# Stack rows at every sixth partition, modulation rows made once on four partitions, and input loads moved ahead of the stack copies

### Which function is being tuned?

```python
mod = (_silu(L0_c) @ L0_wmod).reshape(4, 6, 1, -1)
sa, ca, ga, sb, cb, gb = (mod[:, i] for i in range(6))
ga = (2 * (ga >= 0) - 1) * jnp.maximum(jnp.abs(ga), 0.25)
gb = (2 * (gb >= 0) - 1) * jnp.maximum(jnp.abs(gb), 0.25)
h = _layernorm(x) * (1 + ca) + sa
x = x + ga * attention0(h)       # 16 heads of 16, causal, linear position bias
h = _layernorm(x) * (1 + cb) + sb
x = x + gb * ffn0(h)             # silu(h Wg) * (h Wu) through 1024, then Wd
...                              # layer 1 in the same form: windowed attention
...                              # of 8 heads of 128, then routed experts
```

### What was edited?

Three things. The stack's rows are reordered, so that part r of dimension d lies at partition 6d + r rather than 16r + d; each copy then writes to every sixth partition. The loads of x for batch elements 1 to 3 and of the three FFN weights are issued ahead of the first stack copies. The modulation rows are made by 3 jobs, for four batch elements at once on four partitions, guarded there, written to DRAM, and read back broadcast to 128 partitions (gates of layer 0 at once, the others later, where they were read back already). Beside these, the bias rows of ones are written by VectorE at the program's start (as f32 words whose bits are two bf16 ones) and no longer by GpSimd, and the 32 maxima of group 0 are computed in one run. The list of semaphores is left out.

```diff
@@ -33,9 +33,14 @@
 Q_PARTS = [0, 0, 1, 1, 0, 2]
 K_PARTS = [0, 1, 0, 1, 2, 0]
 BIAS_ROW = 16 * len(Q_PARTS)
+STRIDE = len(Q_PARTS)
 MAX_ROW = BIAS_ROW + 3
 STACK = MAX_ROW + 3
+TWO_ONES = 1.0 + 0x3F80 / 2.0 ** 23
 QT_ORDER = (3, 1, 0, 2)
@@ -56,7 +61,7 @@
             ident_d, identb_d, maskq_d, maskk_d, maskw_d, before_d, kaug_d, thr_d, iota_d, incl_d, w8_d, out_d):
     rows_d = nc.dram_tensor("routed_rows", (SLOTS * P, E), F32).ap()
     yrows_d = nc.dram_tensor("routed_out", (SLOTS * P, E), F32).ap()
-    mod_rows_d = nc.dram_tensor("mod_rows_kept", (1, 16 * E), F32).ap()
+    mod_rows_d = nc.dram_tensor("mod_rows_kept", (1, 24 * E), F32).ap()
     h_kept_d = nc.dram_tensor("h_kept", ((B - 1) * P, NT * E), F32).ap()
     with ExitStack() as ctx:
@@ -122,6 +127,7 @@
         qst = ar(o, 4096).bitcast(BF16).rearrange("p (h n) -> p h n", h=H0); o += 4096
         kst = ar(o, 4096).bitcast(BF16).rearrange("p (h n) -> p h n", h=H0); o += 4096
         parts = ar(o, 3072).bitcast(BF16).rearrange("p (i a n) -> p i a n", i=4, a=3); o += 3072
+        q_ones = ar(0, 4096)[BIAS_ROW:MAX_ROW]
         resid = ar(o, 2048).rearrange("p (i n) -> p i n", i=4); o += 2048
         vaug = ar(o, 2048).rearrange("p (t h c) -> p t h c", t=NT, h=H0); o += 2048
         probs = ar(o, 8 * KM).rearrange("p (h n) -> p h n", h=8); o += 8 * KM
@@ -140,9 +146,10 @@
         wmod = [ar(15360 + 3072 * i, 3072).rearrange("p (c n) -> p c n", c=KE) for i in range(2)]
-        sc_bc = ar(21504, 2048).rearrange("p (l c b n) -> p l c b n", l=2, c=KE, b=B)
-        guard = [oTs[:, 0, :], oTs[:, 1, :]], [ctx0[:, 0:2, :].rearrange("p t e -> p (t e)"),
-                                               ctx0[:, 2:4, :].rearrange("p t e -> p (t e)")]
+        mod_rows = ar(21504, 1536).rearrange("p (g n) -> p g n", g=3)[0:B]
+        half_sign = [oTs[0:B, 0, :], oTs[0:B, 1, :]]
+        size = [ctx0[0:B, 2 * i:2 * i + 2, :].rearrange("p t e -> p (t e)") for i in range(2)]
         gT = ar(15360, 4096).rearrange("p (f n) -> p f n", f=8)
@@ -309,7 +316,7 @@
                     g, st, pt = i // 2, (qst, kst)[i % 2], (Q_PARTS, K_PARTS)[i % 2]
                     sp.wait_ge(s["a_p3"], 4 * b + i + 1)
                     for r, part in enumerate(pt):
-                        sp.dma_start(st[16 * r:16 * r + 16, HG * g:HG * g + HG, :], parts[:, i, part, :])\
+                        sp.dma_start(st[r:r + STRIDE * (D0 - 1) + 1:STRIDE, HG * g:HG * g + HG, :], parts[:, i, part, :])\
                             .then_inc(s[f"a_stack{g}"], 16)
             def max_rows(b, g):
@@ -318,17 +325,21 @@
                     sp.dma_start(qst[MAX_ROW + a:MAX_ROW + a + 1, HG * g:HG * g + HG, :],
                                  mparts[0:32, g, a, :]).then_inc(s[f"a_mrow{g}"], 16)
-            stack(0)
             for b in range(1, B):
                 sp.dma_start(x_all[:, b * NT * E:(b + 1) * NT * E].rearrange("p (t e) -> p t e", e=E),
                              x_rows[:, b]).then_inc(s["in_x"], 16)
             sp.dma_start(wgate, chunks(wgate_d)).then_inc(s["in_ffn"], 16)
             sp.dma_start(wup, chunks(wup_d)).then_inc(s["in_ffn"], 16)
             sp.dma_start(wdown, chunks(wdown_d)).then_inc(s["in_ffn"], 16)
-            sp.wait_ge(s["bc_sb"], 4)
-            sp.wait_ge(s["bc_sb2"], 4)
-            sp.dma_start(mod_rows_d, gates_flat[0:1, 8 * E:24 * E]).then_inc(s["rows_kept"], 16)
+            stack(0)
+            sp.wait_ge(s["rows_sb"], 4)
+            for g in range(3):
+                sp.dma_start(mod_rows_d[0:1, 8 * g * E:8 * (g + 1) * E].rearrange("o (b n) -> (o b) n", b=B),
+                             mod_rows[:, g, :]).then_inc(s["rows_kept"], 16)
+            sp.wait_ge(s["rows_kept"], 16 * 3)
+            sp.dma_start(gates_flat[:, 0:8 * E], mod_rows_d[0:1, 0:8 * E].to_broadcast([P, 8 * E]))\
+                .then_inc(s["g0_in"], 16)
             max_rows(0, 0)
             for dst, src in ((wg1[:, :, :], chunks(wg1_d)), (negbg[0:H1, :], bg_d), (qscale[:, :], qs_d),
                              (kscale[:, :], ks_d), (router[:, :, :], chunks(router_d))):
@@ -350,8 +361,7 @@
             sp.dma_start(w1_raw[:, :, INNER:], chunks(wkv1_d)).then_inc(s["in_w1"], 16)
             sp.dma_start(wo1, chunks(wo1_d)).then_inc(s["in_w1"], 16)
             sp.wait_ge(s["b_u"], 8 * B)
-            sp.wait_ge(s["rows_kept"], 16)
-            sp.dma_start(gates_flat[:, 8 * E:24 * E], mod_rows_d.to_broadcast([P, 16 * E]))\
+            sp.dma_start(gates_flat[:, 8 * E:24 * E], mod_rows_d[0:1, 8 * E:24 * E].to_broadcast([P, 16 * E]))\
                 .then_inc(s["rows_kept"], 16)
             sp.wait_ge(s["b_x"], 1 + TILES)
@@ -411,10 +421,8 @@
             ln_pool(0)
             pool.wait_ge(s["ln_rstd"], 1)
-            gp.memset(qst[BIAS_ROW:MAX_ROW], 1.0).then_inc(s["preset"], 1)
+            gp.memset(vaug[:, :, :, D0:32], 0.0).then_inc(s["preset"], 1)
             pool.wait_ge(s["preset"], 1)
-            gp.memset(vaug[:, :, :, D0:32], 0.0).then_inc(s["preset"], 1)
-            pool.wait_ge(s["preset"], 2)
             gp.memset(vaug[:, :, :, D0:D0 + 1], 1.0).then_inc(s["preset"], 1)
             def third_parts(b, ln=None):
@@ -579,28 +587,18 @@
             for i in range(4):
                 qk_part(0, i, 0)
                 qk_part(0, i, 1)
-            for u in range(B):
-                act.wait_ge(s["bc_ps"], u + 1)
-                row, g = SC1 + 2 * u, ps[:, 2 + u % 2, :]
-                ac.copy(gates_bc[:, row, :], g[:, 0:E])
-                ac.activation(gates_bc[:, row + 1, :], g[:, E:2 * E], ACT.Copy, bias=1.0).then_inc(s["bc_sb2"], 1)
-            def gate_size(u):
-                act.wait_ge(s["bc_ps"], B + u + 1)
-                if u >= 2:
-                    act.wait_ge(s["bc_sb"], u - 1)
-                ac.activation(guard[u % 2][1], ps[:, 2 + u % 2, :], ACT.Abs, scale=0.5).then_inc(s["size_ready"], 1)
-            for u in range(6):
-                gate_size(u)
+            for u in range(2):
+                act.wait_ge(s["rows_ps"], u + 1)
+                ac.activation(size[u], ps[0:B, u, :], ACT.Abs, scale=0.5).then_inc(s["size_ready"], 1)
+            act.wait_ge(s["rows_ps"], 3)
+            ac.copy(mod_rows[:, 2, 0:E], ps[0:B, 2, 0:E]).then_inc(s["rows_sb"], 1)
+            ac.activation(mod_rows[:, 2, E:2 * E], ps[0:B, 2, E:2 * E], ACT.Copy, bias=1.0)\
+                .then_inc(s["rows_sb"], 1)
             act.wait_ge(s["in_ffn"], 48)
-            act.wait_ge(s["rows_kept"], 16)
             for raw, high, low in w0_pieces:
                 ac.copy(high, raw).then_inc(s["w_high"], 1)
             max_parts(0, 0)
-            gate_size(6)
-            gate_size(7)
+            act.wait_ge(s["rows_kept"], 16 * 3)
             act.wait_ge(s["modT_done"], 6)
             with act.Fori(0, B - 1) as b:
                 a_core(b, True)
@@ -802,6 +800,7 @@
                 dve.sem_inc(s[k + "_x"], 1)
             dve.sem_inc(s["d_kept"], 16)
             dve.sem_inc(s["d_lc"], 1)
+            v.memset(q_ones, TWO_ONES).then_inc(s["q_ones"], 1)
             dve.wait_ge(s["in_x0"], 16)
             ln_stats(0, 0)
             ln_apply(0, 0)
@@ -817,21 +816,14 @@
             dve.wait_ge(s["modT_ps"], 1)
             mod_out(0, 0)
-            v.tensor_copy(sc_bc.rearrange("p l c b n -> p (l c b) n"),
-                          scT[:, :, :, :].rearrange("p l c b -> p (l c b)").unsqueeze(2).to_broadcast([P, 16, P]))\
-                .then_inc(s["scbc_done"], 1)
             def gate_rows(u):
-                row = G1 + 2 * u if u < B else G0 + 2 * (u - B)
-                half_sign, size = guard[u % 2]
-                g = ps[:, 2 + u % 2, :]
                 dve.wait_ge(s["size_ready"], u + 1)
-                v.tensor_scalar(half_sign, g, 0.0, 0.5, ALU.is_ge, ALU.subtract).then_inc(s["guard_v"], 1)
-                dve.wait_ge(s["guard_v"], u + 1)
-                v.scalar_tensor_tensor(out=gates_bc[:, row:row + 2, :].rearrange("p k e -> p (k e)"), in0=size,
-                                       scalar=0.125, in1=half_sign, op0=ALU.max, op1=ALU.mult)\
-                    .then_inc(s["bc_sb"], 1)
+                v.tensor_scalar(half_sign[u], ps[0:B, u, :], 0.0, 0.5, ALU.is_ge, ALU.subtract)\
+                    .then_inc(s["signs_done"], 1)
+                dve.wait_ge(s["signs_done"], u + 1)
+                v.scalar_tensor_tensor(out=mod_rows[:, u, :], in0=size[u], scalar=0.125, in1=half_sign[u],
+                                       op0=ALU.max, op1=ALU.mult).then_inc(s["rows_sb"], 1)
@@ -898,23 +890,20 @@
                 resid_of(0, i)
             for i in range(2):
                 v_out(0, i)
+            for u in range(2):
+                gate_rows(u)
+            dve.wait_ge(s["modT_ps"], 3)
+            mod_out(0, 6)
+            mod_out(1, 0)
+            head_maxima(0, 0, (0, 1, 4, 5), 0, 32)
+            max_resid(0, 0)
             dve.wait_ge(s["in_wo0"], 32)
-            for u in range(8):
```

(68 more changed lines are left out.)

### What does the profiler show before the change?

The page is one execution under the profiler, slowest core; times in us unless marked ns, Lnnn a source line. Parts: engine busy times, 40 slices in busy tenths (PEclk is TensorE's granted clock), DMA queues, the critical chain, the costliest instruction groups (busy, mean ns, idle before and its releaser), DMA issues.

```text
span 1188.5 us, 16234 instructions
## 1 busy us (share of the span) xinstructions
PE 1052.2 (89%) x5747; PEld 746.0 (63%) x5748; DVE 602.0 (51%) x1273; ACT 379.6 (32%) x683; POOL 164.9 (14%) x147
## 2 busy tenths in 40 slices
PE   4988899889888986989899999999999999999990
PEld 3754566456655653757787787877778665566660
DVE  4466555466636553345665564665556344222234
ACT  2235412531352133334433533543353121111110
POOL 4022200020011000002102201300310005000015
PEclk9969999989998999889999999999999999999995
DMA  5950720090009001220000000000030562111104
GB/s 181 166 170 30 80 28 2 1 105 1 1 10 97 1 2 46 97 80 1 1 2 1 18 0 0 0 18 0 0 124 1 189 236 71 31 49 44 44 28 149
DMA packets 44803, 62.44 MB, mean 53 GB/s; under 512 B 7159, under 2 KB 37751, under 8 KB 44375
## 3 DMA queue, kind: packets, MB, share of 16 engines
q1 hardware_dynamic: 42126, 54.73, 20.0%
q0 software_dynamic: 2640, 7.21, 1.9%
HBM read 37.33 MB, written 11.81 MB: 41 GB/s over the span
## 4 chain that ended last, share of the span: by engine, by line
PE 70%; DVE 16%; ACT 7%; issue 4%; POOL 1%; DMA 1%; DVEq 0%; POOLq 0%; ACTq 0%; SPq 0%
PE ps L1230 13%; PE ps L1506 8%; PE ps L1243 7%; PE ps L1666 7%; PE ps L1579 5%; PE ps L1301 3%; PE ps L1683 3%; PE ps L1571 3%; DVE arena L860 3%; PE ps L1320 3%; PE ps L1271 2%; ACT arena L667 2%; DVE xhat L759 2%; PE ps L1344 2%; DVE ssq L972 2%
## 5 line engine op out<-in xcount | busy, mean ns | idle before, releaser
L860 DVE TENSOR_REDUCE arena<-ps 128x1 f32<-128x512 f32 (+3 forms) x256 | 119.9, 489 | 51.8 <-PE ps L1303 45.8
L1506 PE MATMUL ps<-arena_parts,gates_bc_parts 128*128 128x512 f32 x384 | 109.9, 408 | 4.3 <-DVE arena L981 3.7
L557 ACT ACTIVATE arena<-ps 128x1280 f32<-128x1280 f32 x64 | 77.5, 1236 | 97.4 <-PE ps L1346 97.4
L1301 PE MATMUL ps<-arena 99*128 99x512 bf16 (+3 forms) x256 | 82.3, 331 | 15.9 <-DVE arena L860 12.6
L764 DVE SCALAR_TENSOR_TENSOR utmp<-ps,gates_bc 128x256 f32<-128x256 f32 x64 | 27.0, 422 | 133.4 <-PE ps L1579 72.2
L1230 PE MATMUL ps<-arena_parts,gates_bc_parts 128*128 128x512 f32 x256 | 90.0, 442 | 0.8 <-ACT arena_parts L514 0.7
L467 POOL TENSOR_TENSOR rnorm<-ssq,minus_half 128x8 f32<-128x8 f32 x32 | 52.7, 1648 | 241.2 <-DVE ssq L975 241.2
L1506 PEld LDWEIGHTS ps<-arena_parts,gates_bc_parts 128*128 128x128 f32 x384 | 69.5, 189 | 24.5 <-DVE arena L981 9.3
L1666 PE MATMUL ps<-arena,gates_bc 128*128 x184 | 82.9, 593 | 0.5 <-ACT gates_bc L713 0.5
L667 ACT ACTIVATE arena<-ps,nmax 128x192 f32<-128x192 f32 (+1 forms) x128 | 50.3, 404 | 93.7 <-DVE nmax L959 93.7
L1344 PE MATMUL ps<-arena 102*128 102x512 bf16 (+3 forms) x256 | 66.3, 305 | 5.2 <-ACT arena L557 2.9
(11 more groups left out here) (184 smaller groups left out, 1986.2 us busy)
## 6 DMA issues: line engine op xcount, KB each, us to landing
arena<-arena SPq DMA_DIRECT2D x96, 128.0 KB, 6.8
arena<-in_gu SPq DMA_DIRECT2D x8, 1024.0 KB, 13.9
WA<-in_dn SPq DMA_DIRECT2D x8, 512.0 KB, 12.2
routed_rows<-arena SPq DMA_DIRECT2D x23, 128.0 KB, 1.9
gates_bc<-routed_rows SPq DMA_DIRECT2D x23, 128.0 KB, 2.0
routed_out<-gates_bc POOLq DMA_DIRECT2D x23, 128.0 KB, 2.0
x_all<-in_x SPq DMA_DIRECT2D x4, 512.0 KB, 13.3
arena<-in_wkv SPq DMA_DIRECT2D x1, 2048.0 KB
```

Of the source, the lines that this page charges most:

```text
L557: ac.activation(probs[:, h % 8, :], banks(3 * (h % 2), 3)[:, 0:KM], ACT.Exp, scale=float(D0) ** -0.5).then_inc(s["a_exp"], 1)
L860: v.reduce_max(rowmax[:, h:h + 1, qt], ps[:, banks_of[u % len(banks_of)], 0:(qt + 1) * P], AX_X)\
L1301: mm(ps[:, bank, 0:(qt + 1) * P], qst[0:MAX_ROW, h, qt * P:(qt + 1) * P], kst[0:MAX_ROW, h, 0:(qt + 1) * P], start=True, stop=False)
L1506: last = mm(ps[:, bank + half, :], h[:, c, t * P:(t + 1) * P], w[:, c, col + half * 512:col + half * 512 + 512], start=(i == 0), stop=(i = ...
```

### How fast was the old version?

| what | value |
|---|---|
| time, median of 3 runs (lowest, highest) | 1190.83 us (1185.22, 1192.2) |
| span of the profiled execution | 1188.5 us |
| PE busy / DVE / ACT / POOL | 89% / 51% / 32% / 14% |
| mean granted TensorE clock | 0.949 of full |
| chain that ended last, by engine | PE 70%, DVE 16%, ACT 7%, issue 4%, DMA 1% |
| first instruction of the loop (L1344) | 82.02 us |
| stack copies (L312): number, KB, median us to landing | 96, 128 KB, 6.8 |

### What did the forecast say?

The prologue's chain of waits, with DMA deciding the first maximum at 40 us, was to bound the gain: loop start near 59 us, 23 us earlier, so 1190.8 - 23 = 1168 us, range 1157 to 1180 us.

### What happened to the run time?

Run time went down by 1.6%.

| | before | after |
|---|---|---|
| median of the time, us (lowest to highest) | 1189.51 (1185.22 to 1192.2) | 1169.45 (1168.85 to 1170.86) |
| span of the profiled execution | 1188.5 | 1169.1 |
| start of the loop | 82.02 | 62.56 |
| from there to the end of the span | 1106.5 | 1106.5 |

The kernel is faster by 1.6%: ratio 0.984, 95% interval 0.9815 to 0.9867. The loop starts 82.02 - 62.56 = 19.5 us earlier, the span is 1188.5 - 1169.1 = 19.4 us shorter. So the whole gain arises in the prologue, and everything behind it takes as long as it did.

What follows compares the result with a forecast made beforehand.

Steps and rivals of the forecast that it cites:

- the sum: Prologue: loop start near 59 us, 23 us earlier than 82.0 us; 1190.8 - 23 = 1168 us.
- The memset: Prologue's start: without GpSimd's 6.92 us memset holding up VectorE, projections end some 5 us earlier, near 27 us.
- The jobs: PE in the prologue: 12 modulation jobs, about 21 us, become 3, about 5.3 us; maxima possible at 36 us.
- DMA decides: First maximum waits for loads (32 us), then half the stack: 40 us taken; 36 to 38 if spreading helps, else 44.
- From the first maximum to the loop: Prologue's end: 0.7 + 12.9 us for the maxima, then 1.9 + 1.85 + about 2 us to copied maxima rows.
- The strongest way to a slower kernel: Stack copies to every sixth partition at half rate, late in prologue and three batch elements: about 1205 us; slower 0.05.

### Why was the prediction right?

The time was forecast at 1168 us and came out at 1169.45, against 1189.51 before; the interval of the ratio is 0.9815 to 0.9867. The place, the direction and the size held; one term of the sum was too small by 3.5 us.

**The main cause.** Before, the loop could start at 82.0 us only, behind 12 modulation jobs that went through PE, ScalarE and VectorE one after the other, and the FFN weights landed late, though they were not yet last there: ScalarE's split of them ended at 72.0 us, the maxima at 73.6 us. In the kernel before:

```profile
68.09 3.89 ACT L600 CAST gates_bc_parts<-WA 128x1024 fp32r<-128x1024 f32 x4 [2.34 <-DMA WA<-in_wdown]
```

Now 3 jobs take 5.34 us of PE, and the weights are in SBUF at 35 us instead of 68 us, so that ScalarE's split of them no longer holds up the maxima rows. These two suffice: the jobs and the early loads alone took 1170.6 us. The jobs are needed: everything but the jobs took 1181.9 us. They are not enough: without the early loads, the spread rows and the moved memset they took 1185.2 us, with the loop at 76.5 us behind the split of the weights that landed at 68.1 us. But the early loads are not the only cure for the late weights: with the stack's copies first and its rows spread the kernel took 1171.35 us, with the copies first and adjacent rows 1181.3 us. So the gain is the jobs and one of the two, early loads or spread rows. The kernel after takes 1169.45 us, and from the loop's start on as long as the one before, 1106.5 us.

**The memset.** The prediction said that without GpSimd's 6.92 us memset PE's projections would end near 27 us. They ended at 26.7 us. But this bought nothing in the end: with the memset put back (and rows on adjacent partitions) PE was ready 6 us later, at 42.3 us, and the loop started at 60.97 us all the same. Without the memset, rows on adjacent partitions too, PE waited 6.04 us and began the maxima at 42.25 us: the stack was not there sooner. The prediction had it so: it let DMA decide the first maximum. The Trainium skill, "SBUF — State Buffer", section "SBUF: two separate sides", says that some VectorE operations and GpSimd exclude each other from a shared port pair for a whole instruction; the trace agrees in kind, with xhat at 8.77 us beside the memset, 7.09 us of it in one of its four instructions, and 2.08 us without it.

**The jobs.** 12 jobs of about 1.77 us, 21 us, were to become 3, about 5.3 us; they took 5.34 us. A matmul whose result has four partitions took as long as one that fills 128 (5.34 us for 24, 7.07 us for the first 32 of before, 0.22 us each), so at the full clock the saving is the number of jobs alone. The 12 of before took more than the forecast had it, 27.3 us of PE (7.07 + 7.11 + 3.72 + 3.49 + 5.89), since some fell into stretches of a lower granted clock: the 8 matmuls behind 61.6 us took 0.44 us each at 0.53.

**DMA decides: the term that was mis-sized.** The prediction took 40 us for the first maximum, between 36 and 38 us if spreading the rows lifts the copies' rate, and 44 us if not. It was 43.5 us. Two steps of it failed. The loads were to be in at 32 us, from their bytes and the best rate of one window; ScalarE got the last weight at 35.0 us. Half of the stack was to take 4 to 6 us with spread rows, 12 us without; it took 43.5 - 35.0 = 8.5 us. Above all, the spread was not what made the difference: with adjacent rows behind the same loads the copies ran at 223 GB/s, not 124, and the first maximum came at 42.25 us. The rate in the kernel before belonged to its order of the queue, not to the rows alone.

**What the prediction left out.** It counted the early loads only as 12 us ahead of the stack. The wait that they remove, ScalarE's for the FFN weights, is no term of its sum. In the kernel after nothing waits for the weights beyond 35 us, so the sum did not suffer; but with the stack's copies first and rows on adjacent partitions the loop started at 70.8 us behind this wait, and at 61.4 us with the loads first.

**From the first maximum to the loop.** The forecast was 0.7 us to VectorE's first maximum, 12.9 us of maxima and 5.75 us to the loop, 19.35 us; measured 0.73 + 12.82 + 5.52 = 19.07 us (62.56 - 43.49). The broadcast of 1 MB was issued at 50.1 us and landed 4.6 us later, within that time, as forecast.

**The sum.** Loop start forecast at 59 us, measured at 62.56 us: a gain of 19.5 us, not 23. The time came within 1.5 us of the forecast all the same, and part of that is luck: the kernel before has a median of 1189.51 us in the comparison, 1.3 us below the 1190.8 us that the sum started from; 1189.5 - 19.5 = 1170.0.

**The strongest way to a slower kernel** was that copies to every sixth partition would be slower. The opposite is the case: over the whole kernel they land in 2.4 us (median) instead of 6.8 us. In the loop this is worth nothing, because no engine waits for them there: with adjacent rows PE's waits in the loop were the same to 0.1 us.

**What stays open.** The three jobs and the computing of the 32 maxima in one run were never parted. The kernel without the memset's move was run with adjacent rows only, and the early loads without the modulation jobs only together with the rest, so the parts have no price of their own in every combination. Starts of the loop are from one profiled execution of each kernel. Differences of 1 to 2 us among the kernels at 1169 to 1171 us lie within their intervals.

### What carries over to other kernels?

When a serial stage is made cheap, follow the next releaser two steps back before counting the gain: with the cheap modulation jobs alone PE stood idle for 19.6 us behind a copy whose input waited for an engine that waited for a load that nothing on the path used; and the queue's own program had a second wait of the same origin, some 4 us short of it. On one queue, the order of loads and copies is part of the critical path; put first what an engine's program order needs first, even if its result is wanted late. A change of several parts should be priced in pairs: here spreading the rows and loading early each cure the same congestion, so either is worth 10 to 11 us without the other (1181.3 us with neither, 1171.35 and 1170.3 us with one) and next to nothing with it (1169.45 us with both).

### What did the runs show of the hardware?

The rate of copies from SBUF to SBUF was not the same behind loads as by themselves. Copies of 128 KB, each from 128 partitions to 16 adjacent ones, moved 119 to 128 GB/s when they followed one another with no load ahead of them, and 219 to 225 GB/s when they stood behind 4.5 MB of loads; the DMA engines were busy all the time in both cases (share 1.17 and 1.15). The same copies to every sixth partition, with no load ahead of them, moved 188 to 202 GB/s with a DMA share of 0.69 to 0.73. There SyncE issued 24 of them in 16.05 us, one in 0.67 us; 131 kB in 0.67 us are 196 GB/s, so by these rows it is the issue that sets that rate.

The Trainium skill, "SBUF — State Buffer", section "Door 1: The DMA port swizzle (why [64,N] ≈ [32,N])", states that partitions 0 to 15 reach 4 of 16 ports, and gives 104 GB/s for them. The traces come near it where the copies run by themselves (119 to 128 GB/s, 14 to 23% more). Behind the loads they do not, at 219 to 225 GB/s; the measurement decides. The same page's section "Can I just issue two DMAs to hit both halves?" answers no, as two DMAs at once serialize; 223 GB/s into groups of 16 partitions is more than such copies moved elsewhere in the same kernel, 130 GB/s. That the loads leave the DMA engines out of step, so that several copies to different groups are under way at once, would explain it, and was not tested.

PE's granted clock was 0.50 (1.2 GHz) from 35 to 45 us, through the new wait for the stack. PE had been busy from 15 us on without a gap until 36.3 us, last with 32 matmuls of four moving columns each (4.34 us). With the stack's copies first and rows spread PE went on to the maxima without a wait, and the clock was 0.50 from 35 to 40 us too; so it is not the wait that lowered it. It cost nothing that the trace shows: VectorE paces the maxima (12.82 us for 32; before, in two runs of 16, 6.45 us each), and the stretch from the loop's start on is as long as before.
